# Graph stage: four value gathers issued together, each over 64 rows and into its own bank

## The edit

All four gathers of a stream are issued first, then the four sums. Each gather has its own PSUM bank of four (2, 3, 0, 1), so it waits only for the messages of the stream before. It reads the 64 rows of its own half, of the matrix and of v2, instead of all 128. The message multiply reads from the new banks; its two buffers and its waits are unchanged.

```diff
@@ -1163,6 +1163,7 @@
     Z_BANKS = (4, 5, 0, 1)
     TURN_BANKS = (7, 6)
+    V_BANKS = (2, 3, 0, 1)
@@ -1350,8 +1351,8 @@
                 def values(n):
                     gr, u = n // 2, n % 2
-                    wait(msg_done, lk * 2 * NG + max(n - 1, 0)) if n >= 2 else wait(msg_done, lk * 2 * NG)
-                    pe.matmul(ps[0:E[l], 2 + n % 2, 0:GT * C], gat[g][1][:, u * E[l]:(u + 1) * E[l]], v2[:, k, GT * gr:GT * gr + GT, :], start=True, stop=True).then_inc(v2g_mm, 1)
+                    wait(msg_done, lk * 2 * NG)
+                    pe.matmul(ps[0:E[l], V_BANKS[n], 0:GT * C], gat[g][1][64 * u:64 * u + 64, u * E[l]:(u + 1) * E[l]], v2[64 * u:64 * u + 64, k, GT * gr:GT * gr + GT, :], start=True, stop=True).then_inc(v2g_mm, 1)
@@ -1360,11 +1361,10 @@
-                for n in range(2 * NG + 1):
-                    if n < 2 * NG:
-                        values(n)
-                    if n:
-                        sums(n - 1)
+                for n in range(2 * NG):
+                    values(n)
+                for n in range(2 * NG):
+                    sums(n)
@@ -1611,7 +1611,7 @@
                     dve.tensor_tensor(msg[0:E[l], n % 2, :, :].rearrange("p t (h d) -> p t h d", d=DH),
-                                      ps[0:E[l], 2 + n % 2, 0:GT * C].rearrange("p (t h d) -> p t h d", h=HEADS, d=DH), s_, ALU.mult).then_inc(msg_done, 1)
+                                      ps[0:E[l], V_BANKS[n], 0:GT * C].rearrange("p (t h d) -> p t h d", h=HEADS, d=DH), s_, ALU.mult).then_inc(msg_done, 1)
```

## What the kernel has to compute

```python
def _gat(x, w_qkv, a_w, src, dst):
    ...
    z = jax.nn.softplus(q[:, :, src] + k[:, :, dst])
    s = jnp.einsum('bteha,a->bteh', z, a_w[0])
    s = jnp.exp(s - s.max(axis=2, keepdims=True))
    sigma = jnp.full((Bx, Tx, J, H), 1e-10, x.dtype).at[:, :, src].add(s)
    attn = s / sigma[:, :, src]
    v1, v2 = jnp.split(v, 2, axis=-1)
    msg = attn[..., None] * v2[:, :, dst]
    agg = jnp.zeros((Bx, Tx, J, H, dh), x.dtype).at[:, :, src].add(msg)
    return x + ((1.0 - BETA) * v1 + BETA * agg).reshape(Bx, Tx, J, Cx)
...
for w, a, g, b, e in layers:      # edges: 49, 120, 49, 120
    xc = _ln(_gat(xc, w, a, e[0], e[1]), g, b)
```

## Where the time went without the edit

| | before |
|---|---|
| median time | 854.19 us |
| profiled execution: time | 857.14 us |
| profiled execution: span of the slowest core | 855.3 us |
| spans of the eight cores | 845.0 to 855.3 us |
| PE busy | 699.0 us (82%) |
| DVE (VectorE) busy | 537.2 us (63%) |
| ACT (ScalarE) busy | 335.6 us (39%) |
| value gathers (L1354), first and last start | 531.8 and 764.2 us |

### Profiler output for the unedited kernel

One profiled execution on the slowest core, in us unless ns is written; L12 is line 12 of the kernel. 1 busy time (PEld: TensorE's weight loads), 2 busy tenths in 40 slices (PEclk: granted clock), 3 DMA queues, 4 the chain that ended last, 5 costly groups with the idle time before them and its releaser, 6 DMA issues. The chain is left out here.

```text
span 855.3 us, 15663 instructions; the slowest of 8 cores (845.0 to 855.3 us)
## 1 busy us (share of the span) xinstructions
PE 699.0 (82%) x6543; PEld 353.1 (41%) x6543; DVE 537.2 (63%) x875; ACT 335.6 (39%) x716; POOL 149.5 (17%) x69
## 2 busy tenths in 40 slices
PE   7999999999998887999575387688966878873477
PEld 3632332233226665677433253233334323323355
DVE  2646666656437677899927654856584685578425
ACT  2224444444445266666223343066224235602113
POOL 4000000000002004888800000230040040012200
PEclk7789999999998998999986787999998899996559
DMA  3200000000000000000000000000000000000001
GB/s 63 62 18 1 1 2 2 1 1 1 1 1 1 2 2 1 3 3 3 2 1 0 1 2 0 1 1 0 1 1 0 1 0 1 1 0 0 2 2 40
DMA packets 14937, 4.84 MB, mean 6 GB/s; under 512 B 13267, under 2 KB 14867, under 8 KB 14867
## 3 DMA queue, kind: packets, MB, share of 16 engines
q1 hardware_dynamic: 13981, 3.67, 2.0%
q10 hardware_dynamic: 886, 0.16, 0.1%
HBM read 3.02 MB, written 0.80 MB: 4 GB/s over the span
## 5 line engine op out<-in xcount | busy, mean ns | idle before, releaser
L358 DVE TENSOR_REDUCE nl_part<-nl_banks 112x1 f32<-112x448 f32 x196 | 112.3, 619 | 86.8 <-PE nl_banks L202 86.3
L329 ACT ACTIVATE nl_probs<-nl_banks 128x448 f32<-128x448 f32 (+1 forms) x175 | 85.9, 541 | 115.7 <-PE nl_banks L243 115.7
L202 PE MATMUL nl_banks<-nl_phi,nl_theta 32*112 32x448 f32 x392 | 98.9, 594 | 0.0
L234 PE MATMUL nl_banks<-nl_theta,nl_phi 32*128 32x448 f32 (+1 forms) x350 | 95.8, 600 | 0.0
L257 PE MATMUL nl_banks<-nl_probs,nl_g 128*33 128x448 f32 (+1 forms) x350 | 86.8, 556 | 0.0
L925 POOL TENSOR_TENSOR nodes<-tri_area,tri_v2s 128x1792 f32<-128x1792 f32 x20 | 79.8, 4026 | 17.9 <-ACT tri_area L763 9.4
L925 DVE TENSOR_TENSOR tri_area<-tri_area,tri_banks 128x1792 f32<-128x1792 f32 x36 | 71.1, 2013 | 3.4 <-ACT tri_banks L829 3.2
L1279 PE MATMUL gat_banks<-gat_gather,nodes 128*64 128x98 f32 (+1 forms) x448 | 46.8, 361 | 28.4 <-POOL nodes L1485 14.3
L1480 POOL TENSOR_TENSOR nodes<-tokens,gat_rows 128x896 f32<-128x896 f32 x8 | 16.7, 2084 | 265.9 <-DVE tokens L1562 265.9
L1291 PE MATMUL gat_banks<-gat_xg,gat_wqk 128*128 128x480 f32 (+2 forms) x80 | 42.9, 626 | 12.4 <-DVE gat_xg L1511 12.4
L1279 PEld LDWEIGHTS gat_banks<-gat_gather,nodes 128*64 128x64 f32 x448 | 29.1, 164 | 54.4 <-issue 26.9
(11 more groups left out here) (233 smaller groups left out, 1176.2 us busy)
## 6 DMA issues: line engine op xcount, KB each, us to landing
out_dram<-fft_Y SPq DMA_DIRECT2D x8, 98.0 KB
gat_wvp<-in_graph_wvp_dram SPq DMA_DIRECT2D x2, 192.0 KB
nl_x_in<-in_x_dram SPq DMA_DIRECT2D x1, 320.0 KB
nl_x_in<-in_x_dram SPq DMA_DIRECT2D x1, 304.0 KB
nl_x_in<-in_x_dram SPq DMA_DIRECT2D x2, 128.0 KB, 3.7
gat_wqk<-in_graph_wqk_dram SPq DMA_DIRECT2D x1, 256.0 KB
fft_tab<-in_dft_dram SPq DMA_DIRECT2D x1, 146.0 KB, 2.2
tri_wo<-in_L_conv_Wo_dram SPq DMA_DIRECT2D x8, 8.0 KB
```

The source lines that it names most:

```text
L202: mm = pe.matmul(bank[0:TT, 0:NQ], projected[THETA][r:r + D, q:q + TT], projected[PHI][r:r + D, kc * NQ:(kc + 1) * NQ], start=True, stop=True)
L234: pe.matmul(at_of(c, m), projected[PHI][r:r + D, m * P:m * P + KT[m]], projected[THETA][r:r + D, cols], start=True, stop=False)
L329: act.activation(probs[0:KT[m], i % 4, :], ps[0:KT[m], S_BANKS[i % 3], 0:NQ], ACT.Exp).then_inc(probs_ready, 1)
L358: dve.tensor_reduce(part[:, t, kc:kc + 1], ps[0:TT, BANK[n], 0:NQ], AX.X, ALU.max).then_inc(dve_out, 1)
```

## Forecast, written ahead of the run

The prediction took a gather, multiply and sum ring to set the end of each of eight backs; 2 x (1.95 + 1.45 + 0.8 + 0.1) = 8.6 us, less something for later gathers, off 854.19 gave 846 us, range 843 to 850.5.

## Timing with the edit

The edit saved 0.83% of the run time.

The changed kernel takes 851.7 us (median of 20 runs), the kernel before, timed beside it, 858.03 us (median of 20). The ratio is 0.9917, with a 95% interval of 0.9889 to 0.9946: 7.1 us less, between 4.6 and 9.5. It is faster, by less than one per cent. The ratio is taken over the fast runs alone, so 7.1 us is not the difference of the two medians (6.3 us). The 854.19 us of the prediction's base was a median of three runs; twenty gave 3.8 us more for the same kernel.

What follows compares the result with a forecast made beforehand.

Steps and rivals of the forecast that it cites:

- a ring between TensorE and VectorE: In each back: gather, message multiply, sum, next gather queued behind that sum; waits of 1.30 and 1.21 us with 120 edges.
- the condition: Four gathers must be over before the first sum, so two, on different halves of the rows, must run at once.
- the strongest rival: Halves run one after the other: first sum of each first stream about 1.35 us late, kernel near 851 us.
- The backs' term: Time saved in the eight backs: 2 x (1.95 + 1.45 + 0.8 + 0.1) = 8.6 us.
- so all of it counts: First stream, 120 edges: VectorE goes on with the residual, so the whole 1.95 us less counts.
- a lower granted clock: Added to the halves running one after the other, it or a little contention would make the kernel slower, about 856 us.
- a little for later gathers: Unsized deduction from the 8.6 us, for later ends of the first gathers.

Runs made afterwards that it cites:

- with filler: Four and six added matmuls, results unread, in two layer-norm gaps of layers two to four: on the kernel before, ratio 1.0020; on the changed kernel, 0.9952.

## Looking back

### Why the prediction was right and wrong

**The mechanism holds.** A back is the short stretch in which a stream's values are gathered (TensorE), multiplied (VectorE) and summed (TensorE); there are eight, and the fronts of the next layer follow each second one. The prediction said that gathers queued behind sums make a ring between TensorE and VectorE, and that issuing them ahead cuts it. The fourth message of a 120-edge layer had waited 1.21 us for its gather; after the change no third or fourth message waits for one. With the order alone, gathers still over 128 rows, the eight backs fell from 64.1 to 59.2 us; with the 64-row halves they fell to 53.8.

**The halves do run at once.** That was the condition, and its failure the strongest rival, with 851 us. Eight gather instructions took 1.77 us, and over 128 rows 3.27. The time of 851.7 us has nothing to do with that rival, although it is close to its figure.

**The backs' term was somewhat small.** Forecast were 1.95 and 1.45 us for the first and second stream with 120 edges, and 0.8 and 0.1 us with 49: 8.6 us. Measured were 2.19, 1.67, 0.91 and 0.39: 10.3 us. The 49-edge second stream was put at 0.1, since its third message hardly waited, but the third message starts 0.17 us and the fourth 0.39 us earlier, and all behind them moves up by as much.

**The step that failed is "so all of it counts".** It took what the backs lose as lost by the kernel, and put the clock of the fronts behind them at nothing; the prediction named a lower granted clock only as something that could make its rival worse. Of the 10.3 us the graph stage (first back to last) kept 5.9 in the first pair of profiles, and a second profile of the changed kernel had 6.3. The rest came back in the fronts, as time in which TensorE ran at 1.2 GHz: 29.0 us of the graph stage before, 44.1 and 46.6 us in the two profiles after. In the stretch from the last back of layer 2 to the first of layer 3, where 1.9 of the 4.4 us came back, time and low clock go together (both profiles of the changed kernel, and the one with the order alone):

| | us at 1.2 GHz in the stretch | stretch, us | cores |
|---|---|---|---|
| before | 13.7 | 52.9 to 53.1 | 8 |
| after | 10.2 | 50.3 | 4 |
| after | 17.1 | 51.5 | 1 |
| after | 20.5 to 23.9 | 54.3 to 54.4 | 11 |
| order alone | 10.2 | 50.3 | 2 |
| order alone | 17.1 | 52.6 | 4 |
| order alone | 20.5 | 53.8 | 2 |

The back's own share of this stretch fell by 1.67 us, so at the old amount of low clock it would be 51.4. Keeping TensorE busy with extra matmuls in the gaps of the layer norms took the low stretches at the front's gathers out, and the stretch became 48.6 to 50.5 us with the change and 51.8 to 52.0 without.

That the fronts got longer by something of the change itself, contention or a later buffer, is a rival, and equal amounts of low clock speak against it. (The stretch to a layer is that from the last back of the layer before to its first.) With 10.2 us at 1.2 GHz, the stretch to layer 3 takes 50.3 us with the 64-row halves and with the order alone, and the stretch to layer 4 takes 65.8 us in both. With 6.8 us of it, the stretch to layer 2 takes 64.5 to 64.6 us before and 64.0 to 64.1 with the order alone, 0.5 us less, of which 0.39 are its shorter back. The amount is not all, though: with 10.2 us the stretch to layer 2 takes 64.8 us on some cores of the changed kernel and 65.7 on others, so it counts too which matmuls the low clock meets. The returned time thus goes with the clock.

Why the low stretches became longer is only partly settled. It is not the thinner back: two extra matmuls there kept the clock at 1.00 through the back and left the stretch at 54.3 us on six of eight cores, and three cores of the changed kernel have 54.3 us without a fall in the back. What remains is that the shorter back brings the front's short matmuls to another moment relative to the rises and falls of the clock. In the three profiles with the 64-row halves (the changed kernel twice, and once with the two extra matmuls) the fall that meets the front's first matmuls comes 8.4 to 8.5 us behind the start of the back on the six cores at 50.3 us, with 3.4 us at 1.2 GHz, and 9.5 to 9.6 us behind it on the seventeen at 54.3 us, with 6.8 to 6.9 us; the one core between has the late fall and 3.4 us. On nine of the seventeen even the gap ahead of that front is the same 3.34 us as on the six. So identical work meets the clock at one of two moments, and which one decides about 4 us; but no run moved the front in time alone, so the link from the shorter back to the later fall is not shown by an experiment. The Trainium skill, "TensorE: Matmul & The Clock Gate", "What's actually happening", says that the point at which the clock changes depends on where the chip's own count stands when the work starts. The trace agrees as far as it goes, with the fall at 8.4 us on two cores and at 9.5 us on six of one execution.

**The forecast of 846 us, with 850.5 as its upper end, was left by two errors together.** The base was 854.19 us, a median of three runs; twenty runs of the same kernel gave 858.03 us, 3.8 us more. The gain was put at 8.2 us (8.6 less a little for later gathers), and the graph stage kept 5.9. With the base alone put right the forecast would be 849.8 us, with the gain alone 848.3, both within the range; with both it is 852.1, and 851.7 was measured. The measured difference is 7.1 us (4.6 to 9.5), so the kernel's times alone do not separate 8.2 from 5.9; the traces do. Two errors in the sum, backs too small by 1.7 us and returned time left out, partly cancelled, which was luck.

The main cause of the measured outcome is thus: the backs are 10.3 us shorter in sum, since no third or fourth message waits for a gather any more, and about 4 us of that are given back as longer stretches of TensorE at 1.2 GHz in the fronts between them. With the order alone the backs shortened by 4.9 us only and about 0.9 us came back (graph stage 4.0 us shorter than before, 31.7 us at 1.2 GHz). Its graph stage is 1.9 us longer than that of the changed kernel, and a difference of this size is within the intervals of the two kernels' times (ratio 0.9917, from 0.9881 to 0.9954, against 0.9903, from 0.9869 to 0.9937, on the same chip).

### What to carry to other kernels

When an engine's queue mixes work that is ready with work that waits for a partner, issue what is ready first, and give it banks of its own; check that the added work ahead of the first dependent instruction is not longer than the partner's first step, and if it is, see whether it splits over row halves that run at once. When the shortened stretch is followed by a gap and then by many short matmuls, don't add the whole gain to the sum: compare the granted clock of the next stretch on every core, as the slowest core counts. For a forecast of one per cent, a base of three runs is too weak: here it was 3.8 us from the median of twenty, and the cores differ by 11 to 14 us before they reach the changed stage.

### What the runs showed of the hardware that was not expected

Eight cores with the same program fell into two sharply separate classes, 226.6 and 231.7 us for the graph stage, and the same two values returned in the second profile of the changed kernel, on another set of cores, with one core between them at 228.7. In the fronts of one layer the classes have TensorE at 1.2 GHz for 3.4 or for 6.8 us, at each of three places.

Two sums into the two halves of the columns also run at once when both are ready: four instructions took 0.97 us in the kernel with the order alone, as long as the two instructions of one sum before the change, while two sums 0.5 us apart took 1.50 us in the changed kernel.

Less work on TensorE went with more time at its low clock. The halves cut the gathers' time from 3.27 to 1.77 us per stream, and the kernel with the halves was at 1.2 GHz for 44.1 us where the order alone had 31.7; the fronts returned 3.5 of the 5.4 us that the halves had won in the backs.

The backs that no longer wait for gathers were also nearly untouched by the clock. When 3.4 us at 1.2 GHz fell within a 120-edge back of the second stream, that back took 10.60 us instead of 9.00 in the kernel before (with filler), and in the changed kernel 7.33 to 7.38 us instead of 7.32 or 7.33, with filler 7.56 at most.
